# Selective scan on one core: C applied by ScalarE to transposed states, with GpSimd taking the denominators

## What was changed

C is no longer multiplied in by VectorE. The states h are transposed by TensorE into PSUM (one bank for each half of the group's tokens), ScalarE reads them with C as its scale, one value for each partition since time now lies on partitions, and a matmul with the identity turns each block back and adds it up. ScalarE also saves and carries the last state, and prepares the normed residual. GpSimd makes the product of the two den blocks, and its factors are ordered anew: factor = den (blocks swapped) x du, x expm1, and dub = factor x (inverse x B). B rows are stored to DRAM once and fetched for each unit by a broadcast transfer instead of a selection matmul. C is projected already transposed. The output adds to X are spread over later units, and the first and last group of the loop are peeled. Lines that are in both kernels stand without a sign; of the removed lines only some are repeated.

```diff
+            sp.wait_ge(b_ready, NG)
+            sp.dma_start(b_rows, B[:, :]).then_inc(b_stored, 16)
+            sp.wait_ge(b_stored, 16)
...
-            with pe.Fori(0, NG) as g:
-                pe.wait_ge(u_ready, len(PIECES))
+            pe.wait_ge(u_ready, len(PIECES))
+            for g in range(NG):
                 pe.wait_ge(comb_ready, PRIMED + g)
                 x = [u[:, bass.ds(g * GRP + c * TOK, GRP)] for c in range(KD)]
                 for c in range(KD):
-                    pe.matmul(bc_ps[0:2 * S_N, :], w_bc[:, c * 2 * S_N:(c + 1) * 2 * S_N], x[c],
+                    pe.matmul(b_ps[0:S_N, :], w_bc[:, c * 2 * S_N:c * 2 * S_N + S_N], x[c],
                               start=(c == 0), stop=(c == KD - 1))
+                for j in range(GT):
+                    for c in range(KD):
+                        pe.matmul(ct_ps[:, j * S_N:(j + 1) * S_N], u[:, g * GRP + c * TOK + j * P:g * GRP + c * TOK + (j + 1) * P],
+                                  w_bc[:, c * 2 * S_N + S_N:(c + 1) * 2 * S_N], start=(c == 0), stop=(c == KD - 1))
...
-                    act.copy(BC[:, bass.ds(g * GRP, GRP)], bc_ps[0:2 * S_N, :])
+                    act.copy(B[:, bass.ds(g * GRP, GRP)], b_ps[0:S_N, :]).then_inc(b_ready, 1)
+                    act.copy(CT[:, bass.ds(g * GT * S_N, GT * S_N)], ct_ps[:, 0:GT * S_N])
...
-        b_ps, c_ps = [ps("b0"), ps("b1")], [ps("c0"), ps("c1")]
-        y_ps, out_ps = [ps("y0"), ps("y1")], [ps("o0"), ps("o1")]
...
+        a_all = sb("a", [P, AHEAD * W])
+        a_bar = [a_all[:, i * W:(i + 1) * W] for i in range(AHEAD)]
+        y_ps = [ps("y0"), ps("y1")]
+        hT_ps, out_ps = [ps("hT0"), ps("hT1")], ps("out")
...
+        @block.sync
+        def _(sp):
+            sp.wait_ge(set_up, SETS)
+            def body(g, first, last):
+                for n in range(S_N):
+                    b, unit = n % 2, g * S_N + n
+                    wait_apart(sp, row_used, unit + 1, (set_up, SETS))
+                    sp.dma_start(b_row[:, b * GRP:(b + 1) * GRP],
+                                 b_rows[n:n + 1, bass.ds(g * GRP, GRP)].to_broadcast([P, GRP]))\
+                        .then_inc(b_landed[b], 16)
+            turns(sp, body)
...
+            prime(pool, *[row_used] * AHEAD, *[den_used] * AHEAD, *[tanh_used] * AHEAD)
+            pool.wait_ge(set_up, SETS)
+            def pair(u, b):
+                wait_apart(pool, den_ready, u + 1, (set_up, SETS))
+                pool.tensor_tensor(inv[:, b * GRP:(b + 1) * GRP], cols(den, b, 0), cols(den, b, 1), ALU.mult)\
+                    .then_inc(pair_ready, 1)
+            def inputs(u, b, g):
+                pool.tensor_tensor(both(cols(factor, b)), both(cols(den, b)),
+                                   du[:, :].rearrange("p (m t) -> p m t", m=KD)[:, :, bass.ds(g * GRP, GRP)], ALU.mult)\
+                    .then_inc(den_used, 1)
+            pair(0, 0)
+            inputs(0, 0, 0)
+            def body(g, first, last):
                 for n in range(S_N):
                     b, unit = n % 2, g * S_N + n
...
+                    more = not (last and n == S_N - 1)
+                    at = g if n + 1 < S_N else g + 1
+                    wait_apart(pool, expm1_ready, unit + 1, (set_up, SETS))
+                    wait_apart(pool, den_used, AHEAD + unit + 1, (set_up, SETS))
+                    pool.tensor_tensor(cols(factor, b), cols(factor, b), cols(tanh, b), ALU.mult).then_inc(tanh_used, 1)
+                    if more:
+                        pair(unit + 1, 1 - b)
+                    wait_apart(pool, inverse_ready, unit + 1, (set_up, SETS))
+                    wait_apart(pool, b_landed[b], (g * (S_N // 2) + n // 2 + 1) * 16, (set_up, SETS))
+                    one = inv[:, b * GRP:(b + 1) * GRP]
+                    pool.tensor_tensor(one, one, b_row[:, b * GRP:(b + 1) * GRP], ALU.mult).then_inc(row_used, 1)
+                    wait_apart(pool, scanned, (unit + 1) * KD, (set_up, SETS))
+                    wait_apart(pool, tanh_used, AHEAD + unit + 1, (set_up, SETS))
+                    wait_apart(pool, row_used, AHEAD + unit + 1, (set_up, SETS))
+                    pool.tensor_tensor(both(cols(dub, b)), both(cols(factor, b)),
+                                       one.unsqueeze(1).to_broadcast([P, KD, GRP]), ALU.mult).then_inc(input_ready, 1)
+                    if more:
+                        inputs(unit + 1, 1 - b, at)
...
+            def take(g, n):
+                b, unit = n % 2, g * S_N + n
+                at = state[:, :].rearrange("p (m s) -> p m s", m=KD)[:, :, n:n + 1]
+                act.activation(at, both(cols(hs, b))[:, :, GRP - 1:GRP], ACT.Identity, scale=carry[:, bass.ds(g, 1)])\
+                    .then_inc(state_saved, 1)
+                for half in range(HALVES):
+                    act.wait_ge(h_turned, unit * HALVES + half + 1)
+                    if half == 0:
+                        wait_unless_first(act, summed, (unit - 1) * HALVES + PRIMED)
+                    for j in range(GT // HALVES):
+                        t = half * (GT // HALVES) + j
+                        last = act.activation(hcT[:, b * W + t * D:b * W + (t + 1) * D], hT_ps[half][:, j * D:(j + 1) * D],
+                                              ACT.Identity, scale=CT[:, bass.ds((g * GT + t) * S_N + n, 1)])
+                    last.then_inc(hc_ready, 1)
+            def body(g, first, last):
                 x = [delta[:, bass.ds(g * GRP + m * TOK, GRP)] for m in range(KD)]
                 for n in range(S_N):
                     b, unit = n % 2, g * S_N + n
                     a = lambda m, t: t[:, m * S_N + n:m * S_N + n + 1]
-                    wait_apart(act, input_ready, unit + AHEAD - 1, (set_up, 1))
+                    wait_apart(act, den_used, unit + 1, (set_up, SETS))
                     for m in range(KD):
-                        act.activation(cols(den, b, m), x[m], ACT.Identity, scale=a(m, A), bias=eps[:, 0:1])
+                        done = act.activation(cols(den, b, 1 - m), x[m], ACT.Identity, scale=a(m, A), bias=eps[:, 0:1])
+                    done.then_inc(den_ready, 1)
+                    wait_apart(act, tanh_used, unit + 1, (set_up, SETS))
                     for m in range(KD):
-                        act.activation(cols(tanh, b, m), x[m], ACT.Tanh, scale=a(m, half_A))
-                    wait_apart(act, scanned, (unit + AHEAD - 1) * KD, (set_up, 1))
+                        done = act.activation(cols(tanh, b, m), x[m], ACT.Tanh, scale=a(m, half_A))
+                    done.then_inc(tanh_ready, 1)
+                    wait_apart(act, scanned, (unit + 1) * KD, (set_up, SETS))
                     for m in range(KD):
-                        done = act.activation(cols(a_bar, b, m), x[m], ACT.Exp, scale=a(m, A))
+                        done = act.activation(a_bar[b][:, m * GRP:(m + 1) * GRP], x[m], ACT.Exp, scale=a(m, A))
                     done.then_inc(bars_ready, 1)
+                    if n >= AHEAD:
+                        take(g, n - AHEAD)
+                    elif not first:
+                        take(g - 1, S_N + n - AHEAD)
+                    if n in (3, 5) and not first:
+                        keep_two(g - 1, (n - 3) // 2)
+            def keep_two(g, part):
+                act.wait_ge(added, PRIMED + g * GT + part * 2)
+                for j in range(2):
+                    t = g * GT + part * 2 + j
+                    act.activation(kept[:, j * D:(j + 1) * D], X[:, rows(t)], ACT.Identity,
+                                   scale=keep_scale[:, bass.ds(t, 1)], bias=keep_shift[:, bass.ds(t, 1)])\
+                        .then_inc(kept_ready, 1)
...
+            dve.wait_ge(set_up, SETS)
+            def factors(u, b):
                 one = inv[:, b * GRP:(b + 1) * GRP]
...
+                dve.wait_ge(pair_ready, u + 1)
                 dve.reciprocal(one, one).then_inc(inverse_ready, 1)
...
+                dve.wait_ge(tanh_ready, u + 1)
+                dve.wait_ge(bars_ready, u + 1)
+                dve.scalar_tensor_tensor(out=cols(tanh, b), in0=a_bar[b], scalar=1.0, in1=cols(tanh, b),
+                                         op0=ALU.add, op1=ALU.mult).then_inc(expm1_ready, 1)
+            def recur(u, b, n):
+                dve.wait_ge(input_ready, u + 1)
+                dve.wait_ge(state_saved, S_N + u - 1)
+                wait_unless_first(dve, h_turned, (u - 1) * HALVES)
                 for m in range(KD):
                     at = m * S_N + n
-                    dve.tensor_tensor_scan(cols(hs, 0, m), cols(a_bar, b, m), cols(dub, b, m),
+                    dve.tensor_tensor_scan(cols(hs, b, m), a_bar[b][:, m * GRP:(m + 1) * GRP], cols(dub, b, m),
                                            state[:, at:at + 1], ALU.mult, ALU.add).then_inc(scanned, 1)
...
+            def add_out(g, part):
+                dve.wait_ge(out_ready, g * 2 + part + 1)
+                dve.wait_ge(kept_ready, g * GT + part * 2 + 2)
```

(124 more changed lines are left out.)

109 lines of the change are left out of this document (31 added, 78 removed).

## What the kernel has to compute

```python
def _mamba_fwd(x, W_in, conv_w, W_B, W_C, W_delta, delta_base, W_tau, A_log, W_out):
    z = x @ W_in
    val, gate = jnp.split(z, 2, axis=-1)
    ...
    val = jnp.transpose(_silu(v), (0, 2, 1))
    B_proj = val @ W_B
    C_proj = val @ W_C
    Delta = jax.nn.softplus((val @ W_delta + delta_base) @ W_tau)
    A = -jnp.exp(A_log)
    dA = Delta[..., None] * A
    A_bar = jnp.exp(dA)
    B_bar = jnp.expm1(dA) / (dA + 1e-06) * Delta[..., None] * B_proj[:, :, None, :]
    def step(h, inp):
        a_t, b_t, c_t, u_t = inp
        h = a_t * h + b_t * u_t[..., None]
        return (h, jnp.sum(h * c_t[:, None, :], axis=-1))
    ...
    return y * _silu(gate) @ W_out + residual
```

## Baseline

| | before |
|---|---|
| median of 3 runs | 5838.19 us |
| profiled execution: its time / its span | 5834.4 / 5832.6 us |
| VectorE busy in the program | 4362.2 us (75%) |
| GpSimd busy in the program | 2709.9 us (46%) |
| ScalarE busy in the program | 2377.9 us (41%) |
| TensorE matmul busy in the program | 3935.1 us (67%) |
| scan instruction, 256 of them | 834.0 us, 3296 ns each |
| reciprocal, 128 of them | 428.3 us, 3346 ns each |
| from 1000 to 2000 us, inside the scan stage | VectorE busy 977.24, GpSimd 709.97, ScalarE 319.42, TensorE 436.85 us |

### Profiler output for the unedited kernel

How to read it: one execution, slowest core, us unless ns; L and a number is a source line. 1 busy time by engine, 2 the same in 40 slices (tenths; PEclk the granted TensorE clock), 3 DMA queues, 4 the chain that set the end, 5 groups by cost and what they waited for, 6 DMA issues and landing times. The chain is left out here.

```text
span 5832.6 us, 81721 instructions
## 1 busy us (share of the span) xinstructions
PE 3935.1 (67%) x27689; PEld 2402.9 (41%) x27691; DVE 4362.2 (75%) x5187; ACT 2377.9 (41%) x3602; POOL 2709.9 (46%) x1660
## 2 busy tenths in 40 slices
PE   3986555434444445569769268888898888996395
PEld 2652111111111111146558036555665556664384
DVE  6882799999999999988600468888887888885301
ACT  1213433333333323312212136666676666776221
POOL 0210576776776766722120235556655666540202
PEclk9998755566666655589779589999999999998597
DMA  2000000000000000000135222122222222210254
GB/s 74 0 4 6 0 0 0 0 0 0 0 0 0 0 0 0 0 16 0 60 127 170 85 63 56 43 49 54 55 59 59 51 52 53 46 41 21 90 189 135
DMA packets 218792, 242.09 MB, mean 42 GB/s; under 512 B 61707, under 2 KB 183492, under 8 KB 217088
## 3 DMA queue, kind: packets, MB, share of 16 engines
q1 hardware_dynamic: 205568, 211.02, 13.3%
q0 software_dynamic: 8704, 24.35, 1.2%
q10 hardware_dynamic: 4224, 2.76, 0.2%
HBM read 119.05 MB, written 35.78 MB: 27 GB/s over the span
## 5 line engine op out<-in xcount | busy, mean ns | idle before, releaser
L971 PE MATMUL mix_scan_y<-mix_scan_hc,ident 128*128 128x512 f32 x512 | 477.2, 1087 | 956.0 <-DVE mix_scan_hc L904 956.0
L2092 DVE TENSOR_TENSOR att_b_prob_low<-att_b_prob,att_b_prob_high 128x1024 f16<-128x1024 f32 (+2 forms) x640 | 773.0, 1208 | 191.1 <-ACT att_b_prob_high L2053 161.5
L895 DVE TENSOR_TENSOR_SCAN mix_scan_h<-mix_scan_a_bar,mix_scan_state,mix_scan_dub 128x512 f32<-128x512 f32 x256 | 834.0, 3296 | 0.1
L2119 DVE TENSOR_REDUCE att_b_neg_max<-att_b_peek 128x1 f32<-128x1024 f32 (+1 forms) x748 | 668.4, 907 | 69.3 <-PE att_b_peek L1941 51.0
L2059 ACT ACTIVATE att_b_prob<-att_b_score,att_soft 128x1024 f32<-128x1024 f32 (+2 forms) x640 | 631.1, 986 | 200.2 <-PE att_b_score L1964 129.8
L852 ACT ACTIVATE mix_scan_a_bar<-mix_val,mix_A 128x512 f32 (+1 forms) x256 | 170.7, 714 | 1219.5 <-DVE mix_scan_h L895 1219.5
L971 PEld LDWEIGHTS mix_scan_y<-mix_scan_hc,ident 128*128 128x128 f32 x512 | 149.9, 323 | 1233.5 <-DVE mix_scan_hc L904 1101.7
L2053 ACT CAST att_b_prob_high<-att_b_prob 128x1024 f16<-128x1024 f32 (+2 forms) x640 | 588.0, 919 | 35.3 <-PE att_b_o L1992 17.6
L1988 PE MATMUL att_b_o<-att_b_vh,att_b_prob_high 128*128 128x65 f16 x4352 | 466.2, 196 | 97.6 <-DVE att_b_heads L2110 55.3
L1988 PEld LDWEIGHTS att_b_o<-att_b_vh,att_b_prob_high 128*128 128x128 f16 x4352 | 401.2, 98 | 220.0 <-DVE att_b_prob_low L2092 127.7
L816 POOL TENSOR_TENSOR mix_scan_dub<-mix_u,mix_scan_b_row 128x512 f32<-128x512 f32 x128 | 279.8, 2186 | 412.6 <-ACT mix_scan_b_row L856 412.6
(11 more groups left out here) (336 smaller groups left out, 9927.2 us busy)
## 6 DMA issues: line engine op xcount, KB each, us to landing
moe_w<-in_L_ffn_W_dram SPq DMA_DIRECT2D x64, 1024.0 KB, 8.1
att_b_crossed<-att_b_raw SPq DMA_DIRECT2D x512, 64.0 KB, 2.0
att_b_q_both<-att_b_halves SPq DMA_DIRECT2D x240, 64.0 KB, 2.0
att_b_k_twice<-att_b_halves SPq DMA_DIRECT2D x240, 64.0 KB, 2.0
moe_slots_in<-moe_route_zero SPq DMA_DIRECT2D x2, 4096.0 KB, 14.2
moe_exp_x<-moe_slots_in SPq DMA_DIRECT2D x32, 256.0 KB, 4.3
moe_slots_out<-moe_exp_y POOLq DMA_DIRECT2D x32, 256.0 KB, 6.7
att_b_q_shift<-att_b_q_both SPq DMA_DIRECT2D x32, 256.0 KB, 3.1
```

What stands on the lines that cost most here:

```text
L895: dve.tensor_tensor_scan(cols(hs, 0, m), cols(a_bar, b, m), cols(dub, b, m), state[:, at:at + 1], ALU.mult, ALU.add).then_inc(scanned, 1)
L971: done = pe.matmul(y_ps[m][:, :], ident[:, :], cols(hc, n % 2, m), start=(n == 0), stop=(n == S_N - 1))
L2092: dve.tensor_tensor(prob_low[:, at:at + width], prob[:, at:at + width], prob_high[:, at:at + width], ALU.subtract).then_inc(low_ready, 1)
L2119: last = dve.tensor_reduce(neg_max[:, first + col:first + col + 1], peek_bank(kind, s)[:, base:base + nb * P], AX.X, ALU.max, negate=True)
```

## On the chip

Change in run time: -3.9%.

The changed kernel takes 5610.85 us (median of 4 runs, 5607.99 to 5611.14) beside 5838.89 us for the kernel before: ratio 0.9608, 95% interval 0.9591 to 0.9625, or 228 us less. The forecast was 5755 us, 5640 to 5850.

What follows compares the result with a forecast made beforehand. The prediction took GpSimd to set the scan stage's unit at 13.2 us: 128 units make 1690 us, plus some 15 us of tail, 93 less than before. With about 10 us more in projection, 5838 - 93 + 10 = 5755 us, range 5640 to 5850.

Steps and rivals of the forecast that it cites:

- The change takes about 3 us a unit from VectorE.: Scan stage: pair product, B product, C products and state copies leave VectorE, about 3 us a unit, leaving 11.15 us.
- VectorE's two-operand work and GpSimd's work exclude each other.: Scan stage: two-operand VectorE work from SBUF and GpSimd work exclude each other; a scan takes 3.29 us, alone 1.23.
- 13.2 us a unit, set by GpSimd.: Scan stage: GpSimd's products, 9.5 us, plus VectorE's excluding work, 3.7 us, make a unit of 13.2 us.
- The sum: Whole kernel: 5838 - 93 for the scan stage + 10 for the projection stage = 5755 us.
- 15 us of tail: Scan stage after the change: some 15 us added to 128 x 13.2 = 1690 us.
- the projection stage and set-up: Projection stage: eight more small accumulations a group and the B store, about 10 us more.
- The group ends: Scan stage: the part of 14.05 us a unit beyond the steady 13.59 lies at group ends, which now overlap.
- The slower case: Scan stage: register waits between GpSimd's products and longer handovers make the unit 14.5 us, kernel near 5910; chance of slower 0.12.
- The faster case: Scan stage: exclusion weaker when work is ordered anew, unit toward 11.5 us, kernel toward 5540 us.

## Afterwards

### Why the direction was right and the time wrong

**What made the kernel faster.** Of 228 us, 151 come from the steady units (127 times 13.59 - 12.40 us), and about 74 from the ends of the groups of 16 units, which cost 71 us beyond the steady units before and nothing now. The main cause is that another engine sets the steady unit. Before, it was VectorE's own sequence of 13.59 us, without a hole: the scans, a slot of 1.43 us in which the products by C run while ScalarE makes the exponential, then the den product (of the two den blocks), expm1, the reciprocal and the product by B. In the changed kernel the den and B products are off it, the slot is gone, and VectorE needs 11.3 us. GpSimd's five products need 12.40 us and set the unit, and VectorE waits 1.10 us for them. That GpSimd sets it is shown: 1.36 us more VectorE work in each unit changed nothing (5609.01 us), and a den product taken off GpSimd saved 105 us (5505.45 us).

Which of the pieces taken off VectorE was needed isn't shown. No run moved the B product alone, and none put the old order of waits into the changed kernel. By the trace, the den and B products had 0.61 + 0.55 = 1.16 us of the old unit, nearly the 1.19 us that it fell. The exponential is ready 0.34 us after the changed kernel's reciprocal starts, so by this estimate the old wait would delay the reciprocal by 0.34 us.

The order of VectorE's work can by itself do more than the whole change does in a unit. The kernel before, with the reciprocal put ahead of the wait for the exponential and of expm1 and with every piece of work where it was, took 5622.06 us beside 5830.99, and its unit was 11.79 us. There two scans took 4.04 us in place of 6.58, because GpSimd's 512-column products stood beside them instead of the 1024-column ones. The slot for the products by C and the exponential stayed (1.33 us in place of 1.43), so the trace gives the gain to the shorter scans and not to the hidden exponential. The changed kernel doesn't have this gain: its scans take 6.57 us. The reordered kernel's group ends still cost 86 us; having them overlapped is the change's second gain, read from the distances between scans and not tried by itself.

**"The change takes about 3 us a unit from VectorE."** True as a count. Of it the products by C were worth nothing in a steady unit. With them cut to 8 of 512 columns, the kernel before took 5822.78 us beside 5834.35, and its unit stayed at 13.59 us: VectorE then waited 1.07 us for the exponential. With them put back as extra work, the changed kernel took 5609.01 us beside 5610.85. The prediction rightly didn't use the 3 us in its sum, which went by GpSimd.

**"VectorE's two-operand work and GpSimd's work exclude each other."** Right. With the decay of even units in PSUM, two scans took 2.45 us beside GpSimd's products, and 5.96 us in the odd units with the decay in SBUF; the kernel fell to 5434.87 us. The Trainium skill, "SBUF — State Buffer", section "Who interferes with whom", states it: a VectorE instruction with two SBUF inputs contends with a GpSimd instruction that reads SBUF, one with at most one SBUF input doesn't. The traces agree: beside GpSimd's products one and the same scan takes 1.23 us with an operand in PSUM, and 3.29 us in the changed kernel with both in SBUF.

**"13.2 us a unit, set by GpSimd."** GpSimd does set it: its products follow one another with at most 0.17 us between two, and VectorE waits 1.10 us ahead of its reciprocal. The size is the step that failed. The sum was GpSimd's products at 9.5 us plus VectorE's excluding instructions at their full length, 3.7 us. Measured are 9.78 us for the products undisturbed and 2.62 us for the three instructions, 12.40 together. A turn of VectorE's costs GpSimd 0.87 us on the mean, not the 1.2 us that the instruction takes. So the unit was put 0.8 us too long. The Trainium skill, "SBUF — State Buffer", section "SBUF: two separate sides", has the shared pair of ports held for the whole instruction, with the other engine fully blocked. What GpSimd lost is less than the recorded length of the VectorE instruction (2.62 against 3.7 us for three), so the recorded length isn't the price. Why it is less isn't shown.

**The sum.** The prediction set 128 x 13.2 = 1690 us and 15 us of tail against 1798 us before. But the 1798 us run from the first scan to the last: they hold 127 distances between units and no tail. The same stretch now takes 1573.6 us (706.2 to 2279.8), 131 us under the forecast. About 102 of these are the size of the unit (127 x 0.8), 13 are one unit too many and 15 the tail. Of the rest of the miss of 144 us, 4 are the projection stage and set-up, which cost 6 us and not 10, 3 the tail, which shrank, and 5 the rest of the program. The size of the unit alone would have left the forecast at 5755 - 102 = 5653 us, inside the range; with the unit too many and the tail it falls below 5640.

**The group ends** were forecast to overlap, and did: 71 us before, none after.

**The two sides.** The slower case, 14.5 us by register waits between GpSimd's products, didn't come: the gaps are 0.17 and about 0.15 us ahead of two products, and none can be seen ahead of the others. The faster case, "the exclusion is weaker when the work is ordered anew", was named at 5540 us (a unit of 11.5 us) and left outside the range, and the measured time lay between it and the likeliest case. Its reason isn't what was found: the scans stand as long as before, and it is the price of a turn to GpSimd that is below the recorded length.

**A part of the change cost time.** With the product of the two den blocks back on VectorE the changed kernel took 5505.45 us, 105 us less: the engine that set the unit was relieved of 512 columns, and VectorE paid with time in which it had waited. Two scans took 4.49 us there in place of 6.57, since they met other products.

### What to carry to other kernels

That an engine is busy 98% of a stretch doesn't mean that each piece of its work costs time: work that runs while another engine's result is under way costs nothing there, and taking it away only uncovers the wait. Where GpSimd and VectorE share a stage, ask which of their instructions meet. Here a change of order, with no work moved, let short products meet the scans and saved 209 us, nearly as much as the whole change (228 us). Which engine sets the unit after a change says what to move next: here the den product should have stayed on VectorE. For the time of GpSimd's chain, add its undisturbed lengths and a part of each VectorE instruction with two SBUF operands (0.87 us of 1.2 here), and ask of each such instruction whether one operand could lie in PSUM.

### What the runs showed of the hardware

- A scan of 128 x 512 float32 takes 1.23 us when GpSimd is idle or when one operand is in PSUM, and about 3.29 us beside GpSimd's products of 1024 columns when both are in SBUF. Busy time counts the standing: 834 us for 256 scans before, beside 315 us (256 x 1.23) for as many undisturbed ones.
- A GpSimd product of 128 x 1024 float32 takes 2.36 us undisturbed and 3.07 to 3.33 us where it has to let a VectorE instruction of 1.2 us through, so it loses a few tenths less than that instruction's recorded length. The Trainium skill, "Perfetto Trace Analysis", section "GPSIMD Engine Instruction", calls GpSimd spans unreliable and asks for start-to-start distances. The distances here bear the same sums out (9.78 and 12.40 us).
- The reciprocal, with one operand, takes 3.35 us beside GpSimd's products and never stretched in any run.
- Which products stand beside the scans decides their length: two scans took 6.57 us beside two products of 1024 columns, 4.49 us beside one of 1024 and then one of 512, and 4.04 us beside two of 512.
